# From the fourth pair on, the attention's inner product and the adapter's down projection become one product of rounded parts

## The chip, the cores and the metric

The kernel runs on one core of one Trainium2 chip. The metric is the device time of one execution in microseconds (us). The engines are named as in the profile: PE is TensorE, PEld its weight loads, DVE VectorE, ACT ScalarE, POOL GpSimd, SP the engine that only issues transfers here.

## The reference

The input `x` has 32 sequences of 128 tokens with 512 channels. Four residual layers follow each other, sequence by sequence:

```
# L0, pooled attention
attn_in = tanh(einsum('bsd,da->bsa', x, W1) + b1)          # 128 inner channels
scores  = einsum('bsa,a->bs', attn_in, v)
p       = softmax(where(mask[type of b], scores[:, None, :], -1e30))   # prefix, postfix or all but itself
x = x + einsum('bjl,bld->bjd', p, x) / count(mask)
# L1, adapter chosen per sequence
z = relu(x @ down_w[id] + down_b[id]);  y = x + z @ up_w[id] + up_b[id]
x = x + layernorm(y) * ln_g[id] + ln_b[id]
# L2, a reaction and diffusion step: second differences along channels and tokens, and zR * x * (1 - x)
x = x + du_dt(x)
# L3, MLP 512 -> 2048 -> 512 with exact gelu, the last 128 outputs by an expert chosen per sequence
x = x + concat(h @ W2 + b2, h @ We[expert] + be[expert])
```

All arrays are float32. The down projection is linear, so the kernel applies it to `x` before the attention mixes the tokens: `z` comes from the mixed `x @ down_w`.

## The kernel before

The 32 sequences go in 16 pairs; a pair has 256 tokens. `step(p, front)` is written once for each engine. In it, pair p goes through the MLP while the pair behind it, s = p + 1, goes through the first three layers, the "front". An order written out by hand ties both together: the MLP's hidden layer has 16 blocks of 128 units, and the loop `for t in range(HC)` runs over these blocks; `STEADY` (line 30) and `LOADS` (line 32) say at which t each piece of the front is issued. Every engine executes its own instructions strictly in the order in which they are written, and waits on semaphores hold up all that stands behind them on the same engine.

At each t PE runs `mlp_in(p, t)` (line 1080, twelve products of 128x256), then the pieces of `front_piece` (line 1262) for that t, then `mlp_out(p, t - 1)` (line 1102, six products of 128x512). Where full float32 precision would be slow, operands are split into a rounded part and the rest ("hi" and "lo", type fp32r), and three products hi·hi, hi·lo, lo·hi are summed. ACT applies gelu (`hidden`, line 565) and rounds, DVE takes the rest (`hidden`, line 823). For t below 4 (`HI_FROM`) DVE rounds h as well.

The pieces that the change touches, for pairs from s = 3 on (`SPLIT_HID_FROM`, 13 pairs):

- t = 0: the inner product of the attention for both sequences at once, with the weights stationary: twelve products of 128x256 (line 1275), result 128 inner channels x 256 tokens in `sc`. ACT adds the bias and takes tanh (`attention_in`, line 575). DVE writes the mask's penalties in six operations (`penalties`, line 834).
- t = 1: one float32 product with `vrep`, in which v is repeated, gives the scores of all keys in every row (`score`, line 1140). DVE adds the penalties and takes the maximum (`scores`, line 855), ACT takes both exponentials (line 582) and rounds x of the first sequence (`split_x`, line 592).
- t = 2: DVE finishes the softmax of both sequences (`soft`, line 870). PE projects the first sequence down in float32 (`project`, line 1162), ACT copies it to `th`.
- t = 3: x of the second sequence is split. t = 4: the first softmax is transposed (`turn_weights`), copied and rounded by ACT.
- t = 5: PE mixes the projected tokens (`mix_projected`, line 1172, which waits for that copy), forms the pooled sum in three rounded products, and projects the second sequence.
- The down weights come into the single buffer `dw_sb`: for the second sequence at t = 3, for the first one of the next pair at t = 6, each after the projection before it. The up weights come to `uw_sb`.
- At the end of a step ACT and DVE split `xT` of the next pair, both sequences in one operation each (lines 644 and 1066).
- At even t ACT and DVE split the experts' weights of two blocks (`split_experts_hi`, line 561, `split_experts_lo`, line 796).

Of the kernel before, what the change touches and what calls it, by code (L numbers as in the profile page):

```python
# [32 lines left out]
LOADS = dict(down=(3, 6), lnb=(6, 9), up=(6, 9), ub=(8, 10), gain=(9, 11), shift=(9, 11), xT=7, x=14)  # L33
# [19 lines left out]
MASK_OPS, LAP_OPS = 8, 12  # L53
VREP_OPS, TAB_OPS = 10, 20
# [22 lines left out]
def build(nc, x, xT, ids, kept_src, once_src, l0_w1, dw, uw, ub, lng, lnb,  # L77
          w1, w2, b2, we, be, out):
    with ExitStack() as ctx:
# [13 lines left out]
        shapes = dict(w1=[P, DC, HID], w2e=[P, HC, W2C], l0_w1=[P, DC, P])  # L93
        with ExitStack() as loaded:
            w1_raw, w2e_raw, l0_w1_raw = (loaded.enter_context(nc.sbuf_tensor(f"{n}_raw", shape, F32))
                                                  for n, shape in shapes.items())
        w1_lo, w2e_lo, l0_w1_lo = (sb(f"{n}_lo", shape, F32R) for n, shape in shapes.items())
        w1_hi, w2e_hi, l0_w1_hi = (sb(f"{n}_hi", shapes[n], F32R) for n in ("w1", "w2e", "l0_w1"))
# [18 lines left out]
        xT_hi, xT_lo = (a[:, :].rearrange("p (c n) -> p c n", c=DC) for a in scratch)  # L117
# [7 lines left out]
        dw_sb = sb("dw_sb", [P, DC, P])  # L125
        uw_sb = sb("uw_sb", [P, D])

        def adapter(k):

            spare = res[:, 0, :].rearrange("p (c n) -> p c n", c=DC)  # L130
            if isinstance(k, int) and k in (1, 3):
                return spare, (res[:, 1, :] if k == 1 else uw_sb[:, :])
            return dw_sb[:, :, :], uw_sb[:, :]
# [30 lines left out]
        before = sb("before", [P, P], BF16)  # L164

        kept = sb("kept", [P, HC + 2 + 3 * NSEQ])
# [11 lines left out]
        half = sb("half", [P, 1])  # L178
        unread = sb("unread", [P, 1])
        nmax = sb("nmax", [P, 2])  # L180
        esum = sb("esum", [P, 2])
        den = sb("den", [P, 2])
        rden = sb("rden", [P, 2])
        stats = sb("stats", [P, 2, 6])
        mv = sb("mv", [P, 2, 2])
        vpe = sb("vpe", [P, 2])
        rstd = sb("rstd", [P, 2])
# [49 lines left out]
        zT_done, z_made, up_done = sem("zT_done"), sem("z_made"), sem("up_done")  # L237
        xT_hi_made, xT_lo_made = sem("xT_hi_made"), sem("xT_lo_made")
# [19 lines left out]
        def _(sp):  # L258
# [25 lines left out]
            def load_down(e, j, k):  # L284
                sp.dma_start(adapter(k)[0], dw[bass.ds(e, 1)].rearrange("a (c p) n -> p (a c) n", p=P)).then_inc(dw_in[j], 16)

            def load_up(e, j, k):
                sp.dma_start(adapter(k)[1], uw[bass.ds(e, 1)].rearrange("a p n -> p (a n)")).then_inc(uw_in[j], 16)
# [48 lines left out]
            def load_front(t, s, j, e, at):  # L337

                k = 2 * s + j
                if t == LOADS["down"][at]:  # L340
                    sp.wait_ge(u_done, k)
                    load_down(e, j, k)
                load_rest(t, s, j, e, at)

            def load_rest(t, s, j, e, at):
# [4 lines left out]
                if t == LOADS["up"][at]:  # L350
                    if isinstance(s, int) and s + j <= SPLIT_FROM:
                        sp.wait_ge(up_done, k)
                    else:
                        sp.wait_ge(wide_lo_made[1 - j], 2 * (s + j - SPLIT_FROM))
                    load_up(e, j, k)
# [7 lines left out]
            def opening():  # L363
# [4 lines left out]
                sp.dma_start(kept[:, :], kept_src).then_inc(kept_in, 16)  # L368
# [29 lines left out]
                sp.wait_ge(up_done, 1)  # L398
# [12 lines left out]
            def step(p, front):  # L411
# [5 lines left out]
                if front:  # L417
                    es_next = [index(1, 2 * s + j) for j in range(2)]
                    e1 = index(0, 2 * s + 1)
                if more:  # L420
                    e2 = index(0, 2 * s + 2)
                for t in range(HC):
# [8 lines left out]
                    if front and t == 4:  # L431
                        load_expert_bias(es_next, s)
                    if front and not first:
# [29 lines left out]
        def _(pool):  # L463
# [7 lines left out]
            def masks():  # L471
                fill(ident[:, :], 0.0)
                fill(after[:, :], 0.0)
                fill(before[:, :], 0.0)
                fill(half[:, :], -0.5)
                fill(lap, 0.0)
                pool.memset(ones_row, 1.0).then_inc(ones_set, 1)
                pool.wait_ge(masks_made, 5)
                mark(ident[:, :], 1.0, 0, 1, -1, ALU.not_equal)
                mark(after[:, :], 1.0, 0, 1, -1, ALU.is_ge)  # L480
                mark(before[:, :], 1.0, 0, -1, 1, ALU.is_ge)
                mark(lap, 1.0, -1, 1, -1, ALU.not_equal)
                pool.wait_ge(masks_made, 9)
                mark(lap, 1.0, 1, 1, -1, ALU.not_equal)
                pool.wait_ge(masks_made, 10)
# [22 lines left out]
            def root(s, j):  # L508
                pool.wait_ge(vpe_made, 2 * s + j + 1)
                pool.tensor_tensor(rstd[:, j:j + 1], vpe[:, j:j + 1], half[:, :], ALU.pow).then_inc(rstd_made, 1)  # L510
# [39 lines left out]
        def _(act):  # L550
# [40 lines left out]

            def split_x(s, j):
# [20 lines left out]
            def split_up(s, j):  # L613
# [3 lines left out]
                act.copy(wide_hi[j], adapter(2 * s + j)[1]).then_inc(wide_hi_made[j], 1)  # L617
# [26 lines left out]
            def split_xT(s):  # L644

                act.wait_ge(x3_made, 2 * s)
                act.wait_ge(xT_in, 16 * s)
                act.copy(xT_hi, xT_v).then_inc(xT_hi_made, 1)

            def opening():  # L650
# [6 lines left out]
                act.wait_ge(masks_made, 4)  # L657
                act.activation(rden[:, 0:1], half[:, :], ACT.Tanh)
# [20 lines left out]
                act.activation(unread[:, :], half[:, :], ACT.Gelu)  # L679
# [8 lines left out]
            def step(p, front):  # L688
                s = p + 1
                more = front and not (isinstance(s, int) and s == NPAIR - 1)  # L690
                first = isinstance(p, int) and p == 0
                for t in range(HC):
# [3 lines left out]
                    if front and not first and t == 0:  # L696
                        attention_in(s)
                    if front and not first and t == 1:
                        exponentials(s)
                    for j in range(2 if front else 0):  # L700
                        if t == STEADY["split_x"][j] and not first:
                            split_x(s, j)
                        if t == STEADY["u"][j] and not first:
# [17 lines left out]
                    if not first and experts_at(t, SPLIT_EXPERTS):  # L721
                        ahead, c = experts_at(t, SPLIT_EXPERTS)
                        if front or not ahead:
                            split_experts_hi(p + ahead, c)
                if front:
# [16 lines left out]
        def _(dve):  # L742
# [8 lines left out]
            def setup():  # L751
# [4 lines left out]
                table(dve.tensor_reduce(rows[:, 1:2], before[:, :], AX.X, ALU.add))  # L756
                table(dve.tensor_scalar(rows, rows, -1.0, float(P), ALU.mult, ALU.add))
# [4 lines left out]
                table(dve.tensor_tensor(cp[:, 2, :], cp[:, 0, :], cp[:, 1, :], ALU.add))  # L762
                table(dve.tensor_scalar(cp[:, 2, :], cp[:, 2, :], -1.0, NEG, ALU.mult, ALU.add))

# [69 lines left out]
            def penalties(s, steps=(0, 1, 2)):  # L834
# [7 lines left out]
                for j in range(2 if 0 in steps else 0):  # L842
                    k = 2 * s + j
                    dve.tensor_scalar(pens[:, j, :], after[:, :], cp[:, 0, bass.ds(k, 1)], None,
                                      ALU.mult).then_inc(pen_made, 1)
                for m, mask in ((1, before), (2, ident)):
                    if m not in steps:
                        continue
                    for j in range(2):
                        k = 2 * s + j  # L850
                        dve.wait_ge(pen_made, 6 * s + 2 * m + j - 1)
                        dve.scalar_tensor_tensor(pens[:, j, :], mask[:, :], cp[:, m, bass.ds(k, 1)], pens[:, j, :],
                                                 ALU.mult, ALU.add).then_inc(pen_made, 1)
# [525 lines left out]
```

## Time and profile before

| | |
|---|---|
| median of 3 runs | 874.35 us (874.23 to 874.72) |
| the profiled execution | 874.66 us, of which the profile's span is 872.8 us |
| PE busy | 866.5 us (99%) |
| PE weight loads | 780.3 us (89%) |
| DVE | 621.3 us (71%) |
| ACT | 464.2 us (53%) |
| POOL | 112.6 us (13%) |

The busy time of an engine is a sum over the whole span. One execution of the loop body (one step) takes 53.1 us. Matmuls overlap in the profile: their recorded durations are longer than the distance between their starts, and the distance is what one costs.

### The profile page before, as it was taken

What the parts mean: (1) busy time and instruction counts of PE and PEld (TensorE: products, weight loads), DVE (VectorE), ACT (ScalarE), POOL (GpSimd) and SP (SyncE); (2) the same over time, 40 slices, a digit from 0 to 9 for tenths busy, and PEclk for the clock granted to TensorE, in tenths of its full rate; (3) what the DMA queues carried; (4) which work ended last, traced back from release to release, by engine and by line L of the source; (5) the groups of instructions that cost most, each with busy time, mean ns of one, the idle gap of its engine ahead of it and who ended that gap; (6) DMA issues with size and microseconds to landing.
All of it is one profiled execution on the core that took longest, in us unless ns stands there. A gap on an engine that the chain in (4) does not pass through costs nothing.

```text
span 872.8 us, 18906 instructions
## 1 busy us (share of the span) xinstructions
PE 866.5 (99%) x5524; PEld 780.3 (89%) x5524; DVE 621.3 (71%) x1299; ACT 464.2 (53%) x990; POOL 112.6 (13%) x161
## 2 busy tenths in 40 slices
PE   9999999999999999999999999999999999999998
PEld 6888999999899999999999999999999999998997
DVE  6889577776867868687685777768778686776721
ACT  2865546455555654646555465555555546455432
POOL 4030111110111100111001111001111001110100
PEclk9999999999999999999999999999999999999999
DMA  8985453644636345363544536445363453633300
GB/s 283 332 280 169 120 153 115 171 132 126 161 108 198 103 139 157 115 191 103 148 145 128 161 113 167 135 126 150 112 198 101 140 164 111 186 107 109 100 2 24
DMA packets 145512, 126.21 MB, mean 145 GB/s; under 512 B 12552, under 2 KB 113544, under 8 KB 145486
## 3 DMA queue, kind: packets, MB, share of 16 engines
q1 hardware_dynamic: 144798, 125.61, 48.0%
q10 hardware_dynamic: 688, 0.30, 0.1%
q8 instruction: 11, 0.18, 0.1%
q14 instruction: 15, 0.12, 0.0%
HBM read 101.75 MB, written 8.39 MB: 126 GB/s over the span
## 4 chain that ended last, share of the span: by engine, by line
PE 98%; DVE 1%; ACT 0%; issue 0%; DVEq 0%; ACTq 0%
PE h_ps L1098 42%; PE acc L1131 27%; PE acc L1136 13%; PE turn L1164 3%; PE sc L1275 2%; PE sc L1154 1%; PE wide L1184 1%; PE sc L1175 1%; PE wide L1192 1%; PE turn L1192 1%; PE wide L1194 1%; PE turn L1194 1%; PE turn L1196 1%; PE wide L1196 1%; PE turn L1184 1%; PE small L1217 1%
## 5 line engine op out<-in xcount | busy, mean ns | idle before, releaser
L571 ACT ACTIVATE h_hi<-h_ps,kept 128x256 fp32r<-128x256 f32 x196 | 93.4, 476 | 293.7 <-PE h_ps L1098 293.7
L831 DVE TENSOR_TENSOR h_lo<-h_ps,h_hi 128x256 fp32r<-128x256 f32 x256 | 108.0, 422 | 173.7 <-ACT h_ps L573 171.7
L1131 PE MATMUL acc<-w2e_hi,h_hi 128*128 128x512 f32 x510 | 211.8, 415 | 0.0
L1131 PE MATMUL acc<-w2e_lo,h_hi 128*128 128x512 f32 x510 | 201.1, 394 | 0.0
L1098 PEld LDWEIGHTS h_ps<-x3T_hi,w_hi 128*128 128x128 f32 x1024 | 155.7, 189 | 19.9
L1098 PE MATMUL h_ps<-x3T_hi,w_lo 128*128 128x256 f32 x1024 | 164.5, 283 | 0.0
L1098 PE MATMUL h_ps<-x3T_lo,w_hi 128*128 128x256 f32 x1024 | 164.5, 283 | 0.0
L1098 PE MATMUL h_ps<-x3T_hi,w_hi 128*128 128x256 f32 x1024 | 163.1, 282 | 0.0
L1136 PE MATMUL acc<-w2e_hi,h_lo 128*128 128x512 f32 x510 | 158.4, 391 | 0.0
L573 ACT ACTIVATE h_ps<-h_ps,kept 128x256 f32<-128x256 f32 x256 | 114.7, 448 | 54.6 <-PE h_ps L1098 48.1
L1098 PEld LDWEIGHTS h_ps<-x3T_lo,w_hi 128*128 128x128 f32 x1024 | 141.0, 191 | 0.0
L1098 PEld LDWEIGHTS h_ps<-x3T_hi,w_lo 128*128 128x128 f32 x1024 | 140.7, 191 | 0.1
L1136 PEld LDWEIGHTS acc<-w2e_hi,h_lo 128*128 128x128 f32 x510 | 95.6, 188 | 22.6 <-DVE h_lo L831 0.6
L798 DVE TENSOR_TENSOR w2e_lo<-w2e_raw,w2e_hi 128x512 fp32r<-128x512 f32 x120 | 106.0, 884 | 6.3 <-ACT w2e_hi L563 6.2
L1131 PEld LDWEIGHTS acc<-w2e_lo,h_hi 128*128 128x128 f32 x510 | 96.6, 189 | 13.8 <-issue 0.7
L1131 PEld LDWEIGHTS acc<-w2e_hi,h_hi 128*128 128x128 f32 x510 | 96.4, 189 | 13.2 <-issue 0.7
L525 POOL TENSOR_TENSOR res<-x,b_sb 128x384 f32<-128x384 f32 x32 | 33.4, 1044 | 323.1 <-DMA out_x<-res 303.9
L563 ACT CAST w2e_hi<-w2e_raw 128x512 fp32r<-128x512 f32 x120 | 74.4, 621 | 0.0
L510 POOL TENSOR_TENSOR rstd<-vpe,half 128x1 f32<-128x1 f32 x32 | 18.8, 588 | 309.4 <-DVE vpe L921 309.4
L514 POOL TENSOR_TENSOR ya<-xt 128x510 f32<-128x510 f32 x31 | 32.2, 1037 | 82.8 <-DVE xt L935 82.8
L803 DVE TENSOR_TENSOR scratch<-xt,scratch 128x512 fp32r<-128x512 f32 x28 | 27.9, 998 | 20.4 <-ACT scratch L596 20.4
L829 DVE CAST h_hi<-h_ps 128x256 fp32r<-128x256 f32 x60 | 25.2, 420 | 10.2 <-ACT h_ps L573 10.2
(197 smaller groups left out, 1013.6 us busy)
## 6 DMA issues: line engine op xcount, KB each, us to landing
w2e_raw<-in_we SPq DMA_DIRECT2D x256, 128.0 KB, 2.2
scratch<-xt SPq DMA_DIRECT2D x60, 224.0 KB, 3.5
xt<-in_x SPq DMA_DIRECT2D x16, 512.0 KB, 3.6
out_x<-res SPq DMA_DIRECT2D x32, 256.0 KB, 2.1
lnb_sb<-in_lnb SPq DMA_DIRECT2D x31, 256.0 KB, 4.3
uw_sb<-in_uw SPq DMA_DIRECT2D x31, 256.0 KB, 4.6
lng_sb<-in_lng SPq DMA_DIRECT2D x31, 256.0 KB, 4.2
dw_sb<-in_dw SPq DMA_DIRECT2D x30, 256.0 KB, 3.5
```

The lines of the kernel that those rows point to most:

```text
L514: pool.tensor_tensor(ya[:, j, 1:D - 1], xt[:, j, 0:D - 2], xt[:, j, 2:D], ALU.add).then_inc(nb_made, 1)
L525: pool.tensor_tensor(res[:, j, 0:SH], x3[:, j, 0:SH], b2_sb[:, :], ALU.add).then_inc(res_made, 1)
L563: act.copy(experts_of(w2e_hi, c), experts_of(w2e_raw, c)).then_inc(e_hi_made, 1)
L571: act.activation(h_hi[:, t % 2, :], h_slot(t), ACT.Gelu, bias=b1_sb[:, t:t + 1]).then_inc(hi_by_act, 1)
L573: act.activation(h_slot(t), h_slot(t), ACT.Gelu, bias=b1_sb[:, t:t + 1]).then_inc(gelu_made, 1)
L798: dve.tensor_tensor(experts_of(w2e_lo, c), experts_of(w2e_raw, c), experts_of(w2e_hi, c).bitcast(F32), ALU.subtract).then_inc(e_lo_made, 1)
L803: dve.tensor_tensor(wide_lo[j], source, wide_hi[j].bitcast(F32), ALU.subtract).then_inc(wide_lo_made[j], 1)
L831: dve.tensor_tensor(h_lo[:, t % 2, :], h_slot(t), h_hi[:, t % 2, :].bitcast(F32), ALU.subtract).then_inc(h_lo_made, 1)
L1098: last = pe.matmul(h_slot(t), w[:, c, t * P:(t + 1) * P], v[:, c, :], start=(c == 0 and i == 0), stop=(c == DC - 1 and i == 2))
L1131: pe.matmul(acc[j][:, :], h_hi[:, t % 2, j * P:(j + 1) * P], w[:, t, cols], start=(t == 0 and i == 0), stop=False)
L1136: last = pe.matmul(acc[j][:, :], h_lo[:, t % 2, j * P:(j + 1) * P], w2e_hi[:, t, cols], start=False, stop=(t == HC - 1))
L1164: last = pe.matmul(dst, xT_of(s)[:, c, j * P:(j + 1) * P], adapter(2 * s + j)[0][:, c, :], start=(c == 0), stop=(c == DC - 1))
```

## The change

For pairs s >= 3 (`late`), sequence by sequence:

- `inner_and_project(s, j)`: xT of one sequence is stationary, and the moving operand is 256 columns wide: the attention's W1 and the adapter's down weights side by side, both as rounded parts (`both_hi`, `both_lo`). Twelve products give 128 tokens x (128 inner channels + 128 projected). It stands at t = 0 for the first sequence and at t = 3 for the second. It replaces the inner product of t = 0 and both float32 projections.
- ACT copies the projected half, DVE adds b1 (a row repeated over partitions), ACT takes tanh, DVE multiplies by v and sums over the channels. PE turns the resulting column into rows of keys by a transpose (`late_score`), at t = 1 and t = 4, in place of the float32 product with `vrep`. Scores, exponential and softmax go by sequence as well.
- The down weights must now be split before PE uses them (`split_down`): for the second sequence at t = 2, for the first one of the next pair at t = 14. Their transfer for the second sequence is issued at t = 1 instead of t = 3.
- x of the sequences is split at t = 1 and 4 instead of 1 and 3. xT is split in two halves.
- The up weights are loaded into `ya` at t = 0 and 2; SP reads one more index in each step (`e0`).
- The mask's penalties take four DVE operations instead of six; the array `before` is gone, and small arrays are packed together.

```diff
+LATE = dict(inner=(0, 3), scores=(1, 4), soft=(2, 5), split_x=(1, 4), down=2, down_next=14)
-LOADS = dict(down=(3, 6), lnb=(6, 9), up=(6, 9), ub=(8, 10), gain=(9, 11), shift=(9, 11), xT=7, x=14)
+LOADS = dict(down=(3, 6), lnb=(6, 9), up=(0, 2), ub=(8, 10), gain=(9, 11), shift=(9, 11), xT=7, x=14)
...
 # SP
-                if t == LOADS["down"][at]:
+                if t == (1 if at == 0 and not (isinstance(s, int) and s < SPLIT_HID_FROM) else LOADS["down"][at]):
                     sp.wait_ge(u_done, k)
                     load_down(e, j, k)
...
+                    e0 = index(0, 2 * s)
...
+                    for j in range(2 if front else 0):
+                        if t == LOADS["up"][j] and not (first and j == 0):
+                            sp.wait_ge(x3_made, 2 * s)
+                            load_up(e1 if j else e0, j, 2 * s + j)
...
 # ACT
+            def split_down(s, j):
+                act.wait_ge(dw_in[j], 16 * (s + 1))
+                act.copy(dw_hi, dw_sb).then_inc(dw_hi_made, 1)
+            def keep_projected(s, j):
+                act.wait_ge(u_done, 2 * s + j + 1)
+                act.wait_ge(zT_done, 2 * s)
+                act.copy(th_of(j), sc[:, 0, P:2 * P]).then_inc(u_copied, 1)
+            def inner_tanh(s, j):
+                act.wait_ge(biased_made, 2 * (s - SPLIT_HID_FROM) + j + 1)
+                act.activation(sc[:, 0, 0:P], sc[:, 0, 0:P], ACT.Tanh).then_inc(tanh_made, 1)
+            def exponential(s, j):
+                act.wait_ge(nmax_made, 2 * s - 2 + j)
+                act.activation(prob[:, j, :], prob[:, j, :], ACT.Exp, bias=nmax[:, j:j + 1],
+                               accum_out=esum[:, j:j + 1]).then_inc(exp_made, 1)
...
                     hidden(p, t)
+                    for j in range(2 if front and late else 0):
+                        if t == LATE["inner"][j]:
+                            keep_projected(s, j)
+                            inner_tanh(s, j)
+                        if t == LATE["scores"][j]:
+                            exponential(s, j)
+                    if front and late and t == LATE["down"]:
+                        split_down(s, 1)
...
+                        if t == (LATE if late else STEADY)["split_x"][j] and not first:
                             split_x(s, j)
...
 # DVE
+            def split_down(s, j):
+                n = 2 * (s - SPLIT_HID_FROM) + j + 1
+                dve.wait_ge(dw_hi_made, n)
+                dve.tensor_tensor(dw_lo, dw_sb, dw_hi.bitcast(F32), ALU.subtract).then_inc(dw_lo_made, 1)
...
+            def weigh(s, j):
+                dve.tensor_tensor(sc[:, 0, 0:P], sc[:, 0, 0:P], vrep[:, :], ALU.mult).then_inc(weighed_made, 1)
...
+                dve.tensor_reduce(score_of[:, j:j + 1], sc[:, 0, 0:P], AX.X, ALU.add).then_inc(summed_made, 1)
...
+                    if front and late and t == LATE["soft"][1]:
+                        late_soft(s, 1)
...
                     hidden(p, t)
+                    if front and late and t == LATE["inner"][0]:
+                        add_inner_bias(s, 0)
...
+                    if front and late and t == LATE["inner"][0]:
+                        weigh(s, 0)
+                    if front and late and t == LATE["scores"][0]:
+                        late_scores(s, 0)
+                    if front and late and t == LATE["soft"][0]:
+                        late_soft(s, 0)
+                    if front and late and t == LATE["down"]:
+                        split_down(s, 1)
+                    if front and late and t == LATE["inner"][1]:
+                        add_inner_bias(s, 1)
+                        weigh(s, 1)
+                    if front and late and t == LATE["scores"][1]:
+                        late_scores(s, 1)
...
 # PE
+            def inner_and_project(s, j):
+                n = 2 * (s - SPLIT_HID_FROM) + j + 1
+                pe.wait_ge(l0_lo_made, 1)
+                pe.wait_ge(xT_lo_made, n)
+                pe.wait_ge(dw_lo_made, n)
+                if j == 1:
+                    pe.wait_ge(u_copied, 2 * s + 1)
+                    pe.wait_ge(ms_made, 2 * s - 4)
+                for c in range(DC):
+                    for i, (v, w) in enumerate(((xT_hi, both_hi), (xT_hi, both_lo), (xT_lo, both_hi))):
+                        last = pe.matmul(sc[:, 0, :], v[j][:, c, :], w[:, c, :], start=(c == 0 and i == 0),
+                                         stop=(c == DC - 1 and i == 2))
+                last.then_inc(u_done, 1)
+            def late_score(s, j):
+                pe.wait_ge(summed_made, 2 * (s - SPLIT_HID_FROM) + j + 1)
+                pe.wait_ge(u_copied, 2 * s + j + 1)
+                pe.transpose(sc[:, 1, j * P:(j + 1) * P], score_of[:, j:j + 1].to_broadcast([P, P]),
+                             ident[:, :]).then_inc(sc_done, 1)
```

On PE `inner_and_project(s, 1)` stands between `mlp_in(p, 3)` and `mlp_out(p, 2)`; `late_score(s, 0)` stands behind `mlp_out(p, 0)`, and `late_score(s, 1)` behind `mlp_in(p, 4)`.

## Rows read from the trace of the kernel before

**Rows 1.** The page: busy time of PE, and PE and its granted clock in 40 slices.
```profile
PE 866.5 (99%) x5524; PEld 780.3 (89%) x5524; DVE 621.3 (71%) x1299; ACT 464.2 (53%) x990; POOL 112.6 (13%) x161
...
PEclk9999999999999999999999999999999999999999
```
**Rows 2.** One step: length, then busy us (and count) by engine, granted clock, DMA share.
```profile
400.73:453.84 53.11, 53.11 (x346) 48.37 (x345) 38.71 (x82) 28.72 (x62) 6.44 (x8) 1.00 0.48 141
```
**Rows 3.** Timeline of PE, same step: start us, length us, what, count.
```profile
400.73 0.46 PE L1275 MATMUL sc<-scratch,l_w_hi 128*128 128x256 f32 x2
...
402.21 0.64 PE L1098 MATMUL h_ps<-x3T_hi,w_hi 128*128 128x256 f32 x4
...
405.47 0.63 PE L1098 MATMUL h_ps<-x3T_hi,w_hi 128*128 128x256 f32 x4
...
406.89 1.06 PE L1164 MATMUL turn<-dw_sb,xT_raw 128*128 128x128 f32 x8
...
409.17 0.65 PE L1098 MATMUL h_ps<-x3T_hi,w_hi 128*128 128x256 f32 x4
...
412.00 0.64 PE L1098 MATMUL h_ps<-x3T_hi,w_hi 128*128 128x256 f32 x4
...
413.44 0.27 PE L1170 MATMUL small<-ident,prob 128*128 128x128 f32 x1
...
414.93 0.64 PE L1098 MATMUL h_ps<-x3T_hi,w_hi 128*128 128x256 f32 x4
```
**Rows 4.** Groups of PE: the inner product's hi parts, eight in each late pair.
```profile
L1275 PE MATMUL sc<-scratch,l_w_hi 128*128 128x256 f32 x104 | 19.9, 289 | 0.0
```
**Rows 5.** Timeline of ACT, same step, with idle time and its releaser in brackets.
```profile
402.62 0.48 ACT L580 ACTIVATE th<-sc,kept 128x256 f32<-128x256 f32 x1 [1.24 <-PE sc L1275]
...
404.32 1.28 ACT L589 ACT_TABLE_LOAD   x1
406.49 0.40 ACT L589 ACTIVATE prob<-prob,nmax 128x128 f32<-128x128 f32 x1 [0.89 <-DVE nmax L868]
...
407.28 0.60 ACT L596 CAST scratch<-xt 128x512 fp32r<-128x512 f32 x1
407.90 1.28 ACT L573 ACT_TABLE_LOAD   x1
409.19 0.45 ACT L573 ACTIVATE h_ps<-h_ps,kept 128x256 f32<-128x256 f32 x1
...
414.51 0.27 ACT L607 COPY prob<-small 128x128 f32<-128x128 f32 x1
```
**Rows 6.** Timeline of DVE, same step.
```profile
403.08 0.67 DVE L852 SCALAR_TENSOR_TENSOR prob<-before,cp,prob 128x128 f32<-128x128 bf16 x2
...
406.03 0.42 DVE L868 TENSOR_REDUCE nmax<-prob 128x2 f32<-128x256 f32 x1
...
409.68 0.42 DVE L829 CAST h_hi<-h_ps 128x256 fp32r<-128x256 f32 x1 [0.39 <-ACT h_ps L573]
...
410.86 0.61 DVE L889 SCALAR_TENSOR_TENSOR prob<-prob,rden,ident 128x128 f32<-128x128 f32 x2
411.39 0.68 DVE L798 TENSOR_TENSOR w2e_lo<-w2e_raw,w2e_hi 128x512 fp32r<-128x512 f32 x1
...
414.62 0.42 DVE L831 TENSOR_TENSOR h_lo<-h_ps,h_hi 128x256 fp32r<-128x256 f32 x1 [1.15 <-ACT h_ps L573]
...
418.50 0.28 DVE L807 TENSOR_TENSOR side_lo<-sc,side_hi 128x128 fp32r<-128x128 f32 x1
```
**Rows 7.** Timeline of SP's queue around the step's start: DMA issues.
```profile
397.57 0.93 SPq L322 DMA_DIRECT2D w2e_raw<-in_we  x2
403.28 1.00 SPq L335 DMA_DIRECT2D out_x<-res  x2
404.58 5.86 SPq L322 DMA_DIRECT2D w2e_raw<-in_we  x4
```
**Rows 8.** The tile of the down weights: time from issue to landing.
```profile
DMA to landing us min/median/max: 2.7/3.5/5.9
```

More of the change, by code:

```diff
@@ L677, in opening @@
                 exponentials(1)
-                act.activation(unread[:, :], half[:, :], ACT.Gelu)
+                act.activation(unread, half, ACT.Gelu)
                 split_turned(0, 0)
@@ L724, in step @@
                             split_experts_hi(p + ahead, c)
+                    if more and not first and t == LATE["down_next"]:
+                        split_down(s + 1, 0)
                 if front:
@@ L843, in penalties @@
                     k = 2 * s + j
[L844 to L853, printed above, removed]
+                    dve.tensor_scalar(pens[:, j, :], after[:, :], cp[:, 0, bass.ds(k, 1)], cp[:, 1, bass.ds(k, 1)],
+                                      ALU.mult, ALU.add).then_inc(pen_made, 1)
+                for j in range(2 if 1 in steps else 0):
+                    k = 2 * s + j
+                    dve.wait_ge(pen_made, 4 * s + j + 1)
+                    dve.scalar_tensor_tensor(pens[:, j, :], ident[:, :], cp[:, 2, bass.ds(k, 1)], pens[:, j, :],
+                                             ALU.mult, ALU.add).then_inc(pen_made, 1)
             def scores(s):
@@ L1014, in step @@
                 first = isinstance(p, int) and p == 0
+                late = not (isinstance(s, int) and s < SPLIT_HID_FROM)
                 for t in range(HC):
@@ L1031, in step @@
                         k = 2 * s + j
-                        if t == STEADY["split_x"][j] and not first:
+                        if t == (LATE if late else STEADY)["split_x"][j] and not first:
                             split_wide_lo(xt[:, j, :], j, 2 * (s - SPLIT_FROM) + 1)
@@ L1278, in front_piece @@
-                if t == 1 and not (isinstance(p, int) and p == 0):
+                if t == 1 and not late and not (isinstance(p, int) and p == 0):
                     score(s)
+                if late and t == LATE["inner"][1]:
+                    inner_and_project(s, 1)
+                if late and t == LATE["scores"][1]:
+                    late_score(s, 1)
                 for j in range(2):
                     k = 2 * s + j
-                    if t == STEADY["u"][j] and not (isinstance(p, int) and p == 0):
+                    if t == STEADY["u"][j] and not late and not (isinstance(p, int) and p == 0):
@@ L1320, in step @@
                         mlp_out(p, t - 1)
+                    if front and t == LATE["scores"][0] and not (isinstance(s, int) and s < SPLIT_HID_FROM):
+                        late_score(s, 0)
                     if front and t == HC - 1:
```

186 lines of the change are left out of this document (104 added, 82 removed).

## The prediction

> **What bounds the kernel now.** I read the page's busy times first, then one step by windows, then the timelines of PE, ACT, DVE and SP in that step. PE is busy 99% of the span at the full granted clock [rows 1], and in one step of 53.11 us it is busy 53.11 us [rows 2]: it never waits. So two things alone can change the time: what PE is given to do, and whether PE is made to wait, since it has no idle time in which a wait could hide. DVE (38.7 of 53.1 us) and ACT (28.7) have room on average [rows 2]; what matters is when each finishes a piece. I call 400.73, where the front's first product starts, zero (Z), and the late pairs are 104/8 = 13 [rows 4].
>
> **PE's own work.** Costs are distances of starts [rows 3]. A t with no front piece (t = 3): 412.00 - 409.17 = 2.83. The inner product at t = 0: 402.21 - 400.73 = 1.48. The score at t = 1: 405.47 - 402.21 - 2.83 = 0.43. A projection at t = 2: 409.17 - 405.47 - 2.83 = 0.87. A transpose at t = 4: 414.93 - 412.00 - 2.83 = 0.10. Per late pair the change removes the score and two projections (0.43 + 2 x 0.87 = 2.17) and adds twelve products of the shape of the inner product (1.48) and two transposes (0.20): 1.68. The combined product at t = 0 has the same number, shape and type as the one it replaces. Gain 0.49, say 0.5 us in a pair. Its bounds: the added product between twelve of `mlp_in`'s at 1.44 (406.89 - 405.47 is 1.42, rounded up) and 1.6, a transpose of a repeated column up to twice 0.10; so a gain of 0.2 to 0.55.
>
> **A new wait at t = 3.** `inner_and_project(s, 1)` waits for the split down weights of the second sequence, and both the transfer and the split can only begin after the same buffer was used at t = 0. Two chains lead to it.
>
> When PE arrives: `mlp_in(p, 3)` began at 409.17 and lasts 1.44, but the score and the projection ahead of it are gone and one transpose has come: 409.17 + 1.44 - 0.43 - 0.87 + 0.10 = 409.41, Z + 8.7 [rows 3].
>
> Chain by ACT and DVE. At t = 2 DVE runs `hidden(p, 2)`, then the softmax of the first sequence, then the split. `hidden(p, 2)` needs ACT's gelu, which today starts only at 409.19, since ACT stands in front of it with the exponentials (from 406.49), the rounding of x (407.28) and the load of gelu's table (407.90, 1.28 us) [rows 5]. DVE follows at 409.68 and is through the softmax of both sequences at 411.39 [rows 6]. What shifts: the maximum comes 0.1 to 0.3 later (before it DVE gets bias, product with v and a sum, 0.28 each, and 0.1 of waits between, 0.94; it loses the two operations with `before`, 0.67, and 0.1 to 0.2 by the half-size score operations; half-size xT splits start it 0.1 to 0.2 later) [rows 6]. I take 0.2. One exponential instead of two saves 407.28 - 406.49 = 0.79 / 2 = 0.4 [rows 5]; one softmax scaling instead of two saves 0.27, rather less than half of the 0.61 [rows 6]. So DVE starts the split at 411.39 + 0.2 - 0.4 - 0.27 = 410.92, needs 0.68 (as the split of the same size at 411.39) and 0.05 of semaphore: 411.65.
>
> Chain by transfer. SP issues the last of the old step's loads to 398.50 and the first store at 403.28 [rows 7]: 4.78 us in which it reads six indices, 0.8 each. A seventh index (0.8) and the load of up weights (0.4) now stand before it. From 403.28 to 404.58 it issues two stores (1.30), then two expert loads (0.97), then the down weights: 403.28 + 1.2 + 1.30 + 0.97 = 406.75. Landing takes a median 3.5 [rows 8]: 410.25. ACT rounds (0.61), DVE takes the rest (0.68), with two semaphores of 0.05: 411.64. ACT is free by then (its gelu would start at 408.99).
>
> Both chains end at 411.65, PE is there at 409.41: a wait of 2.24. Two chains that end together are late together more often than one, so I take 2.3. Bounds: 1.9 (SP as today, DVE with no shift and a shorter split, 0.6) and 4.6 (landing at its maximum 5.9 instead of 3.5). Behind this wait stand `mlp_out(p, 2)` and all further matmuls; none of it comes back, since PE has no idle time later in the step.
>
> **A new wait at t = 5.** The second exponential now stands at t = 4, between the two gelus of t = 4 and the copy of the first transposed softmax, for which `mix_projected(s, 0)` at t = 5 waits. Today ACT starts this copy at 414.51, 1.07 after PE ended `mlp_in(p, 4)` (413.44) [rows 3, 5]. New before it: the load of the exponential's table, 1.28 (it needs no maximum, as at 404.32, where it starts long before the one of 406.45 is there); the exponential, 0.40; the rounding of x of the second sequence, moved from t = 3, 0.62 from start to start (407.90 - 407.28) [rows 5]. The maximum itself is there in time: DVE's h_lo at 414.62, 0.36, then an addition and a maximum of 128x128 at 0.33 each give 415.65, the table 415.79 [rows 6]. So the copy ends at 414.51 + 1.28 + 0.40 + 0.62 + 0.27 = 417.08, PE sees it at 417.13. PE itself, in the same count, ends `mlp_in(p, 5)` at 414.93 + 1.44 + 0.10 for the second transpose = 416.47. Wait 0.66. Bounds: 0.3 and 1.2, the upper if the maximum or the rounding of the pooled weights (0.27) comes late too. The gelu of t = 5 then needs its table again (1.28), but its h is wanted at t = 6, 2.9 us later, and that hides it.
>
> **What stays hidden.** The column sum for `late_score(s, 0)`: the product ends at 402.21, ACT copies from 402.62 (as tanh today, [rows 5]), then bias 0.28, the four remaining penalties about 1.0, product and sum 0.6: near 404.8, against PE at 400.73 + 1.48 + 2.83 = 405.04. The slack is 0.2, and a miss of 0.3 would only make the wait at t = 3 shorter by as much, unless DVE is late by it as well. For `late_score(s, 1)` the same chain without penalties has 2.8 us (one `mlp_out` and one `mlp_in`) for some 1.9. The split at t = 14 falls where DVE must deliver h_lo within the next 2.83 us; I cost it at nothing, and at up to 0.3 if the cover fails. Up weights come earlier than today. The opening loses a few small operations of POOL and DVE that PE does not wait for: nothing.
>
> A rule of the Trainium skill speaks against this change more strongly than my rows: ScalarE: Activation LUTs, What ACT_TABLE_LOAD costs, says that a switch to another set costs the load of 1283 ns and a drain of about 1380 ns. The row shows the load (1.28) and the next activation 0.01 behind its end, and no drain before it (the rounding of x started at 407.28 and took 0.60, the load began at 407.90). By the rule both waits would be 1.38 longer, and the time 942; by the row they are as above. What the same page calls the remedy, batching by set, is what the change gives up: it goes from two switches in a step to four.
>
> **Sum.** Per late pair: 2.3 + 0.66 - 0.5 = 2.46; over 13 pairs +32.0 us. On the profiled execution (874.66, its span 872.8 and 1.9 around it) that is 906.7. It lies 0.3 above the median of 874.35, so I predict 906.3, rounded to 906.
>
> **Rivals.**
> *Faster, neither wait:* PE's count alone decides, 874.35 - 13 x 0.5 = 868. For it: both engines have room on average. Against it: the order on DVE and ACT is fixed, and the rows leave 2.2 us lacking at t = 3. It decides if gelu of t = 2 and the down weights come 2.3 us earlier. Chance 0.10.
> *Only the first wait:* if the table load does not delay t = 5: 874.35 + 13 x 1.8 = 898. Only the second: 874.35 + 13 x 0.16 = 876. Chance 0.08 for the first, 0.03 for the second.
> *The transfer is late:* stores, up weights and experts are in the queues ahead of the down weights; with 5.9 to landing the wait is 4.6 and the time 874.35 + 13 x 4.76 = 936. Against it: that is the longest of all its landings, and half of them take 3.5 or less. Chance 0.07.
> *The granted clock falls:* it is at its upper level, 2.4 GHz, in all slices [rows 1], and PE has not waited in a step. If the waits took it to 1.2 GHz for the product and the t that follow (1.48 + 2.83 at double the time), 4.3 us in a pair would be added: 962. The rows show no fall to go by. Chance 0.02. The drain of the rule above, 942, gets 0.02.
>
> **How the numbers follow.** My forecast has 0.68; its own range, from 1.9 + 0.3 - 0.5 = 1.7 to 3.1 + 0.9 - 0.4 = 3.6 per pair, is 896 to 921. The range on record reaches down to 890, which takes in the first wait alone, and up to 922: outside are the faster rival, the second wait alone and the late ends, some 0.2. About 0.2% can be told from no change here. Faster 0.10; same 0.02 (part of the second wait alone, or a smaller pair of waits that eats the gain); slower 0.88.
>
> **What would show it.** In the new profile PE's busy time is about 6 us lower (13 x 0.5) while its idle time rises from nothing to some 38: 30 before the first weight load or matmul of the combined product of t = 3, released by DVE's split of the down weights; 8.6 before the mix into `sc` (L1175 today), released by ACT's copy. ACT has 27 loads of each table instead of 14. The step takes 55.6 us instead of 53.1. I am wrong if the wait at t = 3 is under 1 us, if PE waits elsewhere (the score's transposes above all), or if the granted clock leaves its upper level.

## The result and the profile after

The changed kernel takes 929.6 us (928.2 to 929.8, 4 runs) against 874.5: a ratio of 1.062, 95% interval 1.0597 to 1.0642. I had said 906 with a range of 890 to 922. It is slower, as forecast, but by 55 us instead of 32, outside the range. One run of a later kernel took 1060 us at a granted clock of 0.753 and is left out of its median.

The page of the changed kernel: busy time, the chain that ended last, and the combined products of the hi parts (busy us, mean ns, then idle time of PE before it).

```profile
PE 881.1 (95%) x5472; PEld 786.4 (85%) x5472; DVE 660.2 (71%) x1437; ACT 513.6 (55%) x1068; POOL 108.8 (12%) x159
...
PE 93%; issue 4%; DMA 1%; DVE 1%; SPq 0%; ACT 0%; DVEq 0%
...
L1368 PE MATMUL sc<-l_dw_hi,scratch 128*128 128x256 f32 x208 | 48.4, 315 | 39.7 <-issue 39.7
```

PE, which waited nowhere in a step before [rows 2], is at 95%, and 39.7 us of idle time stand before the combined product. But its busy time has risen too, from 866.5 to 881.1, although it has less to do. Both are seen in one pair. Windows of the changed kernel, from the start of the front (653.94) on; the last numbers are granted clock, DMA share, GB/s:

```profile
653.94:662.56 8.62, 8.62 (x63) 7.95 (x61) 6.43 (x20) 5.71 (x11) 0.53 (x1) 1.00 0.48 143
662.56:665.60 3.04, 0.16 (x2) 0.00 (x0) 2.75 (x7) 1.64 (x4) 2.25 (x4) 1.00 0.64 203
...
667.30:668.70 1.40, 1.40 (x6) 1.11 (x5) 0.53 (x2) 0.53 (x2) 0.00 (x0) 0.51 0.11 27
668.70:670.00 1.30, 1.30 (x5) 1.01 (x4) 0.36 (x2) 0.00 (x0) 0.00 (x0) 0.50 0.00 0
670.00:671.00 1.00, 1.00 (x8) 1.00 (x7) 0.00 (x0) 0.00 (x0) 0.00 (x0) 0.63 0.00 0
671.00:672.00 1.00, 1.00 (x11) 1.00 (x10) 0.00 (x0) 0.11 (x1) 0.00 (x0) 1.00 0.00 0
```

PE waits over 3 us, starts again, and then has half its clock (0.50, that is 1.2 of 2.4 GHz) from 667.3 to some 670.7. Its timeline there (start us, length us, what, idle before it), which answers to [rows 3]:

```profile
661.13 0.64 PE L1193 MATMUL h_ps<-x3T_hi,w_hi 128*128 128x256 f32 x4
...
665.79 0.38 PE L1368 MATMUL sc<-l_dw_hi,scratch 128*128 128x256 f32 x1 [3.07 <-issue]
...
667.32 0.61 PE L1226 MATMUL acc<-w2e_hi,h_hi 128*128 128x512 f32 x1
667.73 0.63 PE L1226 MATMUL acc<-w2e_lo,h_hi 128*128 128x512 f32 x1
...
669.87 1.03 PE L1193 MATMUL h_ps<-x3T_hi,w_hi 128*128 128x256 f32 x4
...
671.69 0.27 PE L1376 MATMUL sc<-ident,few 128*128 128x128 f32 x1
...
673.30 0.65 PE L1193 MATMUL h_ps<-x3T_hi,w_hi 128*128 128x256 f32 x4
...
674.90 0.46 PE L1270 MATMUL sc<-prob,th 128*128 128x128 f32 x2
```

The products of 128x512 start 0.41 to 0.43 apart instead of 0.23, `mlp_out` takes 2.55 (669.87 - 667.32) instead of 1.38, `mlp_in` 1.82 instead of 1.44. The mix of t = 5 starts 1.60 behind 673.30, 0.16 more than the 1.44 of its predecessor. Two starts of the combined product, eleven late pairs apart, give the mean pair: (767.65 - 136.94) / 11 = 57.34 us, against 53.11 [rows 2].

```profile
136.94 0.28 PE L1368 MATMUL sc<-l_dw_hi,scratch 128*128 128x256 f32 x1
...
767.65 0.28 PE L1368 MATMUL sc<-l_dw_hi,scratch 128*128 128x256 f32 x1
```

The timeline of ACT in the same pair, against [rows 5]:

```profile
660.97 1.28 ACT L581 ACT_TABLE_LOAD   x1
662.27 0.45 ACT L581 ACTIVATE h_ps<-h_ps,kept 128x256 f32<-128x256 f32 x1
663.81 0.62 ACT L602 CAST l_dw_hi<-l_dw_raw 128x512 fp32r<-128x512 f32 x1 [1.09 <-DMA l_dw_raw<-in_dw]
...
672.86 1.28 ACT L615 ACT_TABLE_LOAD   x1
674.15 0.40 ACT L615 ACTIVATE prob<-prob,kept 128x128 f32<-128x128 f32 x1
...
674.56 0.24 ACT L633 COPY prob<-small 128x128 f32<-128x128 f32 x1
...
674.86 0.63 ACT L622 CAST scratch<-xt 128x512 fp32r<-128x512 f32 x1
```

DVE, against [rows 6]; then POOL beside it; then the issue of the down weights in SP's queue, against [rows 7]:

```profile
662.75 0.42 DVE L869 CAST h_hi<-h_ps 128x256 fp32r<-128x256 f32 x1 [1.07 <-ACT h_ps L581]
...
663.55 0.86 DVE L904 TENSOR_TENSOR kept<-kept,cnt 128x1 f32<-128x1 f32 x1
...
664.92 0.68 DVE L877 TENSOR_TENSOR l_dw_lo<-l_dw_raw,l_dw_hi 128x512 fp32r<-128x512 f32 x1
```
```profile
663.41 0.99 POOL L533 TENSOR_TENSOR res<-x,b_sb 128x384 f32<-128x384 f32 x1
```
```profile
660.14 0.38 SPq L290 DMA_DIRECT2D l_dw_raw<-in_dw  x1
```

The chain that I had forecast is the one seen: gelu behind a table load at 662.27, DVE's h, the softmax, the split of the down weights ending at 665.60, PE at 665.79. Within it one thing stands out: a DVE product of 128x1 takes 0.86 us. The kernel before has the same in another place, which I had not read: DVE's split of x took 1.38 us in the step of [rows 6], while POOL's sums ran from 407.72 on, and so in twelve of the thirteen late pairs. In the last pair POOL is not beside it:

```profile
407.91 1.38 DVE L803 TENSOR_TENSOR scratch<-xt,scratch 128x512 fp32r<-128x512 f32 x1 [1.46 <-ACT scratch L596]
...
779.62 0.69 DVE L803 TENSOR_TENSOR scratch<-xt,scratch 128x512 fp32r<-128x512 f32 x1 [1.45 <-ACT scratch L596]
```

The low clock does not follow every wait. The changed kernel has thirteen waits at t = 3, of 2.3 to 3.6 us. Behind nine of them the clock falls to 0.50, for some 3.4 us each and 6.8 in the first pair, where it fell while PE still waited. Behind four it stays at 1.00, two of them as long as the others (3.25 and 3.11). One of these, with the stretch behind it:

```profile
723.44 0.38 PE L1368 MATMUL sc<-l_dw_hi,scratch 128*128 128x256 f32 x1 [3.11 <-issue]
...
724.00:730.00 6.00, 6.00 (x41) 5.48 (x40) 2.41 (x8) 2.48 (x5) 0.00 (x0) 1.00 0.08 19
```

This pair takes 56.11 us from one front to the next, the pair of 653.94 takes 57.60.

### The profile page after: what moved, and what is told of

Its sections match the earlier page's. It is cut to its first block, busy times and chain, and to the rows that moved or that the text cites. A ratio compares the mean times of both kernels' runs of the same rounds, so it can differ in the third digit from the quotient of the medians.

```text
span 927.7 us, 19127 instructions
## 1 busy us (share of the span) xinstructions
PE 881.1 (95%) x5472; PEld 786.4 (85%) x5472; DVE 660.2 (71%) x1437; ACT 513.6 (55%) x1068; POOL 108.8 (12%) x159
## 4 chain that ended last, share of the span: by engine, by line
PE 93%; issue 4%; DMA 1%; DVE 1%; SPq 0%; ACT 0%; DVEq 0%
PE h_ps L1193 40%; PE acc L1226 26%; PE acc L1231 13%; PE sc L1368 5%; PE sc L1270 1%; PE wide L1279 1%; PE wide L1287 1%; PE wide L1289 1%; PE turn L1287 1%; PE turn L1289 1%; PE wide L1291 1%; PE turn L1291 1%; PE turn L1279 1%; DMA xT_raw<-in_ub 0%; DMA l_dw_raw<-in_dw 0%
## 5 line engine op out<-in xcount | busy, mean ns | idle before, releaser
L1226 PE MATMUL acc<-w2e_lo,h_hi 128*128 128x512 f32 x510 | 204.9, 402 | 0.0
L1193 PE MATMUL h_ps<-x3T_hi,w_hi 128*128 128x256 f32 x1024 | 165.4, 284 | 0.0
L1226 PEld LDWEIGHTS acc<-w2e_lo,h_hi 128*128 128x128 f32 x510 | 99.1, 194 | 14.5 <-issue 0.7
L1226 PEld LDWEIGHTS acc<-w2e_hi,h_hi 128*128 128x128 f32 x510 | 98.8, 194 | 13.8 <-issue 0.7
L1368 PE MATMUL sc<-l_dw_hi,scratch 128*128 128x256 f32 x208 | 48.4, 315 | 39.7 <-issue 39.7
L1368 PEld LDWEIGHTS sc<-l_dw_hi,scratch 128*128 128x128 f32 x208 | 38.3, 214 | 42.3 <-issue 42.3
L518 POOL TENSOR_TENSOR few<-few 128x1 f32<-128x1 f32 x32 | 18.8, 587 | 333.8 <-DVE few L995 333.8
```

What stands on the lines that cost most here:

```text
L518: pool.tensor_tensor(rstd[:, j:j + 1], vpe[:, j:j + 1], half, ALU.pow).then_inc(rstd_made, 1)
L1193: last = pe.matmul(h_slot(t), w[:, c, t * P:(t + 1) * P], v[:, c, :], start=(c == 0 and i == 0), stop=(c == DC - 1 and i == 2))
L1226: pe.matmul(acc[j][:, :], h_hi[:, t % 2, j * P:(j + 1) * P], w[:, t, cols], start=(t == 0 and i == 0), stop=False)
L1368: last = pe.matmul(sc[:, 0, :], v[j][:, c, :], w[:, c, :], start=(c == 0 and i == 0), stop=(c == DC - 1 and i == 2))
```

## The experiments

The theory after the result: all of the loss is the wait at t = 3, longer than forecast, and the low clock that it leaves behind. Rivals: the other new work costs PE as much once the wait no longer covers it; or what follows the wait is slow for a reason other than the clock.

**The wait removed at its cause.** For the second sequence the first one's split down weights are used: not loaded, not split, not waited for.

```diff
-                pe.wait_ge(dw_lo_made, n)
+                pe.wait_ge(dw_lo_made, s - SPLIT_HID_FROM + 1)
...
-                    if front and late and t == LATE["down"]:
-                        split_down(s, 1)
```

> From the fourth pair on the second sequence uses the first sequence's split down weights: its own are neither loaded nor split, and PE has nothing to wait for at t = 3. All products, transposes and table loads stay. Theory 1 (the whole loss is the wait of 3.05 us before the second combined product plus the matmuls at 1.2 GHz behind it, some 1.5 us in a pair): both go, 929.6 - 13 x 4.55 = 870, with an opening that may or may not lose its 1.8 us again; 868 to 876. Theory 2 (the other new work, table loads and score by sequence, costs PE as much as the wait does once the wait no longer covers it): 885 to 905.

Measured: 881.25 us (6 runs), ratio 1.0062 (1.0041 to 1.0082). 48 of the 55 us are gone, so the wait and what hangs on it are the loss, but not all of it, and 870 was missed by 11. The trace has 7.7 us of the rest as idle time before the transpose of the column sum:

```profile
L1373 PE MATMUL sc<-ident,few 128*128 128x128 f32 x26 | 7.7, 296 | 7.7 <-DVE few L890 7.7
```

With the wait at t = 3 gone, PE comes to t = 4 before DVE has the second column sum. The wait had covered this second one; theory 2 is right about that, in a smaller size than it gave, and 881 lies between the two forecasts.

**The wait filled.** Products into a free PSUM bank ahead of the second combined product, 24 or 12 of them.

```diff
+                for i in range(24 if j == 1 else 0):
+                    pe.matmul(wide[:, 0:TOK], w1_hi[:, i % DC, 0:P], x3T_hi[:, i % DC, :], start=True, stop=True)
                 pe.wait_ge(l0_lo_made, 1)
```

> The changed kernel with 24 products of 128x256 into a free PSUM bank ahead of the second combined product, 24 x 0.12 = 2.9 us in the place of the 3.05 us of waiting; the split weights come as late as before. Theory 1 (the wait moves the clock to 1.2 GHz, and that costs 1.5 us in a pair apart from the wait): granted clock back at 1.00, the wait shrinks to some 0.2, and 929.6 - 13 x 1.5 = 910. Theory 2 (what comes behind the wait is slow for another reason, say a queue filled anew, and the clock has no part in it): 929 to 931.

> The same with 12 products, 1.44 us, so that 1.6 us of waiting stay. Theory 1a (the clock falls after long waits only): granted clock 1.00, 910 as with 24. Theory 1b (the clock falls after any wait of over a us): 0.98 and 925 to 930. Theory 2: 929 to 931.

Measured: 914.7 us (914.3 to 915.9) with 24, 917.1 (914.4 to 918.9) with 12, which overlap. The groups with 24, then with 12, in the same columns:

```profile
L1370 PE MATMUL sc<-l_dw_hi,scratch 128*128 128x256 f32 x208 | 42.7, 288 | 2.0 <-issue 1.8
```
```profile
L1370 PE MATMUL sc<-l_dw_hi,scratch 128*128 128x256 f32 x208 | 43.0, 289 | 20.7 <-issue 20.7
```

The second combined product starts when it did, 11.8 us after the first (11.9 in the changed kernel), since the split weights come as late; only the work put in the gap differs. With 24 the clock stays at 1.00 behind every wait. So 929.6 - 914.7 = 14.9 us, 1.1 in a pair, were the clock's. The mean pair, from the same eleven pairs as above, is (753.67 - 136.97) / 11 = 56.06 instead of 57.34 us, 1.3 less:

```profile
136.97 0.28 PE L1370 MATMUL sc<-l_dw_hi,scratch 128*128 128x256 f32 x1
...
753.67 0.28 PE L1370 MATMUL sc<-l_dw_hi,scratch 128*128 128x256 f32 x1
```

With 12 a recorded wait of 20.7 / 13 = 1.6 us stays in each pair. Behind twelve of these thirteen waits the clock stays up, and they cost their own length. Behind one it falls all the same:

```profile
371.52 0.38 PE L1370 MATMUL sc<-l_dw_hi,scratch 128*128 128x256 f32 x1 [1.75 <-issue]
...
372.90:376.30 3.40, 3.40 (x12) 2.82 (x11) 0.89 (x3) 0.53 (x2) 0.00 (x0) 0.50 0.09 18
```

Theory 1a, that only long waits lower the clock, is therefore not right, and neither is 1b. In the two runs with 12 that took 918.5 and 918.9 us the clock is 0.994 over the span, against 0.998 and 0.996 in the other two. Longer waits are followed by the low level more often, but the length does not decide it alone. What does, these runs do not show.

**The split in time.** The second down weights are loaded at the end of the step before into `ya`'s second half, which is free then, rounded at t = 0, and split at t = 1.

```diff
+                        load_x_after(s + 1)
+                        if not first:
+                            e3 = index(0, 2 * s + 3)
+                            sp.dma_start(down_next, dw[bass.ds(e3, 1)]...).then_inc(dw_in[1], 16)
...
-                act.copy(dw_hi, dw_sb).then_inc(dw_hi_made, 1)
+                act.copy(dw_hi, down_next if j else dw_sb).then_inc(dw_hi_made, 1)
```

> The second sequence's down weights are loaded a step ahead into the free half of ya, rounded by ACT at t = 0 behind the first product, and the rest taken by DVE at t = 1 behind the first scores; the second up weights follow into the same place once they are split. The work is all there. Theory 1 (order of transfer and split is the cause): no wait before the second combined product; 870 if nothing else is late. I see one candidate: with DVE no further ahead than now, the second column sum is ready some 0.4 to 1.0 us after PE wants it at t = 4, which would give 875 to 883. Theory 2 (the chain by ACT's gelu and table loads, not the down weights, holds PE at t = 3): over 895.

Measured: 888.6 us (886.8 to 891.6), ratio 1.0154 (1.0121 to 1.0186), between the two forecasts. No idle time before the combined product, and again the transpose, by more than I had allowed. Its group, then one pair: DVE ahead of the second column sum, POOL beside it, and PE:

```profile
L1384 PE MATMUL sc<-ident,few 128*128 128x128 f32 x26 | 7.7, 296 | 14.7 <-DVE few L899 14.6
```
```profile
740.26 0.67 DVE L912 TENSOR_TENSOR kept<-kept,cnt 128x1 f32<-128x1 f32 x1
...
741.43 1.51 DVE L846 TENSOR_TENSOR w2e_lo<-w2e_raw,w2e_hi 128x512 fp32r<-128x512 f32 x1
...
744.26 0.30 DVE L896 TENSOR_TENSOR sc<-sc,vrep 128x128 f32<-128x128 f32 x1 [0.33 <-ACT sc L619]
```
```profile
741.29 1.10 POOL L541 TENSOR_TENSOR res<-x,b_sb 128x384 f32<-128x384 f32 x1
```
```profile
745.02 0.32 PE L1384 MATMUL sc<-ident,few 128*128 128x128 f32 x1 [1.33 <-DVE few L899]
```

What I had not allowed for is POOL again. The 128x1 product takes 0.67 instead of 0.15, and the rest of the experts' block 1.51 instead of 0.68, 1.35 us together. In the last pair, where this second operation takes 0.69, no idle time is recorded before the transpose. The wait for tanh, 0.33, is the smaller part.

**The order of t = 5.** ACT rounds the second sequence's x before it copies the first softmax's transpose.

```diff
                         if t == (LATE if late else STEADY)["split_x"][j] and not first:
                             split_x(s, j)
+                    for j in range(2 if front else 0):
...
                         if t == STEADY["pt"][j]:
                             copy_weights(s, j, at_of[0])
```

> The changed kernel with one order turned round on ACT at t = 4: the second sequence's x is rounded before the first softmax's transpose is copied, as the prediction had read the code. Theory 1 (the missing wait at t = 5 is only this order): the mix of t = 5 is released 0.62 us later, a wait of about 0.7 us stands before it, 929.6 + 13 x 0.55 = 937. Theory 2 (the copy is hidden at t = 5 either way): 929 to 931.

Measured: 940.65 us (939.7 to 943.9), 11 above the changed kernel; the loss in the trace is at the mix:

```profile
682.76 0.65 PE L1194 MATMUL h_ps<-x3T_hi,w_hi 128*128 128x256 f32 x4
...
684.89 0.46 PE L1271 MATMUL sc<-prob,th 128*128 128x128 f32 x2 [0.52 <-issue]
```

2.13 between the starts, 0.69 more than 1.44: nearly the 0.66 of the prediction, which belongs to this order and not to the change's. That accounts for 13 x 0.53 = 7 of the 11 us. The rest goes with the clock: it is 0.973 to 0.976 over the span in all four runs instead of 0.979 to 0.980, and in this trace it falls behind all thirteen waits at t = 3 instead of nine. Why one more wait of 0.7 us, 9 us behind the long one, goes with that stays open.

**POOL out of the way.** POOL's residual sums wait for the second column sum.

```diff
                 need(pool, stored, 32 * p)
+                if not (isinstance(p, int) and (p < 2 or p == NPAIR - 1)):
+                    pool.wait_ge(summed_made, 2 * (p + 1 - SPLIT_HID_FROM) + 2)
```

> The changed kernel with POOL's residual sums of t = 2 held back until the second column sum of t = 3 is made, so that they no longer run beside DVE's softmax and split. Theory 1 (DVE's 0.86 us for a 128x1 product is POOL's doing): that product takes 0.15 again, DVE starts the split when ACT has rounded, the wait shrinks by 0.3 to 0.5 us: 923 to 926, less still where the shorter wait lets the clock stay up. Theory 2 (the 0.86 has another cause): 929 to 931.

Measured: 924.3 us (922.8 to 926.2, three runs). The durations of the 128x1 product, here and before that in the changed kernel:

```profile
L907 DVE TENSOR_TENSOR kept<-kept,cnt x26: 149/150/155, 147.1 to 838.9; 128x1 f32<-128x1 f32 x26
```
```profile
L904 DVE TENSOR_TENSOR kept<-kept,cnt x26: 154/194/925, 146.8 to 845.8; 128x1 f32<-128x1 f32 x26
```

The 0.86 was POOL's doing: the DVE operation began at 663.55, 0.14 us after POOL's of 663.41, and ended with it. The Trainium skill has this (SBUF — State Buffer, SBUF: two separate sides): a DVE operation with two inputs in SBUF and a GpSimd operation that reads SBUF exclude each other for the length of an instruction. The rows agree: 0.86 beside POOL, 0.15 without it. Freeing DVE of it is worth 5.3 us, 0.4 in a pair and not 0.7, since ACT's rounding is next in the chain. In the profiled executions the second combined product comes 0.37 us earlier in the mean pair, and the clock falls behind eight waits instead of nine.

**Everything in time.** On the kernel with the early down weights: first the addition of b1 at t = 3 ahead of h; then also the experts' rest from t = 2 to the end of t = 3, and POOL held back.

```diff
+                    if front and late and t == LATE["inner"][1]:
+                        add_inner_bias(s, 1)
                     hidden(p, t)
...
+                    at = 2 if front and late and t == 3 else None if front and late and t == 2 else t
```

> The kernel with the early down weights (888.6) and DVE's addition of b1 at t = 3 ahead of that t's h instead of behind it, so that ACT's tanh lies beside h. Theory 1 (what PE waits for at t = 4 is DVE's queue before the second column sum): tanh's 0.3 us of waiting and no more leave the chain, 888.6 - 13 x 0.35 = 884. Theory 2 (the score's transpose waits for something off DVE): 888 to 890.

> As the last, and DVE's rest of two experts' blocks goes from t = 2 to the end of t = 3 (0.6 us off the chain), POOL's residual sums behind the second column sum (0.3 to 0.7 us off it). All work is there. Theory 1: PE waits nowhere in the front, its own saving of 0.5 us in a pair shows: 874.4 - 13 x 0.5 = 868 to 870, below the kernel before. Theory 2 (a further chain comes up behind, say h of t = 3 or the mix of t = 5): 872 to 882.

Measured: 883.9 us (881.8 to 887.6), then 871.3 (870.8 to 874.1), ratio 0.9948 (0.9931 to 0.9966). The first brought 4.7 us, for the 13 x 0.35 that tanh's wait had cost. With all three changes PE waits for no column sum, and the kernel is 0.5% faster than the kernel before the change. How the last 12.6 us divide between POOL and the experts' rest was not measured. The group of the transposes:

```profile
L1389 PE MATMUL sc<-ident,few 128*128 128x128 f32 x26 | 7.1, 273 | 0.0
```

**The copy ahead of the table.** Last, ACT at t = 4 copies the transpose before it loads the exponential's table.

```diff
                         if t == LATE["scores"][j]:
+                            if j == 1:
+                                copy_weights(s, 0, at_of[0])
+                                round_weights(s, 0)
                             exponential(s, j)
```

> The kernel with everything in time (871.3) and, on ACT at t = 4, the copy and the rounding of the first softmax's transpose ahead of the second exponential and its table load. Theory 1 (the mix at t = 5 starts 1.60 us after that t's products began instead of 1.44, since the copy comes behind table and exponential): the 0.16 us go, 871.3 - 13 x 0.16 = 869.2. Theory 2 (0.16 is hidden, or the later exponential holds up something else): 871 or more.

Measured: 868.5 us (867.8 to 872.8), ratio 0.9931 (0.9909 to 0.9952), the fastest of all. Its first combined products, twelve pairs apart, give (767.22 - 136.74) / 12 = 52.54 us for a pair. That is 0.25 less than in the kernel with everything in time (52.79), of which the earlier mix explains 0.16:

```profile
136.74 0.28 PE L1384 MATMUL sc<-l_dw_hi,scratch 128*128 128x256 f32 x1
...
767.22 0.28 PE L1384 MATMUL sc<-l_dw_hi,scratch 128*128 128x256 f32 x1
```

## Why the prediction was right and wrong

Per late pair, forecast against measured:

| step | forecast | measured |
|---|---|---|
| PE's own work | -0.5 | -0.57 (53.11 - 52.54, nothing waits) |
| wait at t = 3 | 2.3 | 3.2 (665.79 - 662.56) |
| wait at t = 5 | 0.66 | 0.16 |
| lower clock behind the wait | 0 | 1.3 (57.34 - 56.06, the filled kernel) |
| sum | 2.46 | 4.1, of 57.34 - 53.11 = 4.2 |

**PE's own work** was right but for a hair, 0.57 where my bounds ended at 0.55: PE stood at `mlp_in(p, 3)`'s end 8.62 us after the start of the front, where I had 8.68. The added product took 1.44, the lower of my bounds, and so did the one at t = 0, where the one that it replaces took 1.48.

**The wait at t = 3** had the right place, cause and chain, and the wrong size, 2.3 instead of 3.2. The issue of the transfer came 6.2 us after the front's start (forecast 6.0), gelu at 8.33 (forecast 8.26), DVE's h at 8.81 (8.75). What failed is the step "DVE is through the softmax": I took its durations over from the old pair, where POOL's residual sums ran earlier and stretched the split of x instead (1.38). In the new one these sums, which wait for the stores, came later, beside the softmax, and 0.15 became 0.86. DVE began the split 10.98 us after the front's start (forecast 10.19). The other 0.14 is the time from the split's end to PE's start, 0.19 (665.79 - 665.60) instead of 0.05. Taking POOL away then left the transfer and ACT's rounding as the next in the chain (ACT rounds at 9.87, forecast 9.5). The two chains lie within 0.4 us of each other.

**The wait at t = 5** failed in reading the code, not in a duration. I put the rounding of x ahead of the copy because both belong to t = 4; but the loop goes over the sequences outside and the pieces inside, so the first sequence's copy comes before the second one's rounding. With the order that I had assumed the trace has 0.69, with the real one 0.16.

**The clock** was the costliest miss: a term that I had put at nothing measured 1.1 us in a pair by the times of all runs, 1.3 in the profiled one. I had it as a rival with a chance of 0.02, since no row of the kernel before shows it below 1.00. It is 0.50 behind nine of the thirteen waits, for some 3.4 us behind eight of them. My price for it was too high, 4.3 us in a pair for doubling all that follows: the low level ended before the t did, so that it costs some 1.5 us where it comes (57.60 against 56.11), and it does not come in every pair. The Trainium skill states the mechanism (TensorE: Matmul & The Clock Gate, What's actually happening): the clock depends on how busy PE has been, and is 1.2 GHz when it is idle. The trace agrees on both levels. The kernel before, whose PE waits nowhere in a step, has no row that shows this.

**The range** did not hold either. I added its upper end up from 3.1 and 0.9, although my bounds for the two waits were 4.6 and 1.2. With these and the smallest gain, 0.2, it is 874.35 + 13 x 5.6 = 947, and the measured 929.6 lies inside, though the clock is no part of that sum.

**The drain** that the Trainium skill adds to a table load (ScalarE: Activation LUTs, What ACT_TABLE_LOAD costs), which would have made it 942, is absent after the change as before: the load of 660.97 ends at 662.25, gelu starts at 662.27. ACT has 27 loads of each table in the steps, as forecast (26 and 1 at the exponentials, 14 and 13 at the gelus).

**The opening** I had at nothing. It took 1.8 us more in the profiled execution. Nearly all of it is half the clock: the products of 18.67 to 22.16 took 3.49 us, those of 18.56 to 20.39 before took 1.83. A new wait of 0.8 us for the bias rows' transfer stands ahead of it, but PE had come earlier by nearly as much.

```profile
15.54 1.09 PE L1305 MATMUL wide<-xT_raw,w_raw 1*128 1x512 f32 x2 [0.77 <-DMA xT_raw<-in_ub]
```
```profile
18.70:20.50 1.80, 1.80 (x6) 1.43 (x6) 1.62 (x6) 0.00 (x0) 0.00 (x0) 0.53 1.10 315
```

The wait alone does not decide it. The kernel with the early down weights has the same wait (0.79) and keeps its clock in that stretch; the one with everything in time has no such wait and loses it:

```profile
18.70:22.40 3.70, 3.57 (x15) 2.55 (x15) 2.79 (x7) 1.55 (x3) 0.55 (x1) 1.00 1.10 333
```
```profile
18.70:22.40 3.70, 3.66 (x11) 2.63 (x10) 1.78 (x6) 0.67 (x2) 0.55 (x1) 0.59 1.09 325
```

Nor need it be the change's: the unchanged kernel in the later runs took up to 879.7 us, with a clock of 0.995 to 0.998 in most of its slower runs.

**The faster rival** was a real one, at 868 as worked out, and the last two experiments reach it: 871.3 and 868.5. What decided against it was what I had written, the point at which the down weights are split; moving that point, and the column sum that then came up, was enough. Some 0.1 us of 4.2 in a pair I can't assign; the wait at t = 3 varies from pair to pair.

## What to carry to other kernels

Where an engine is the bound and never idles, price a new wait at its length and add a price for the clock that may fall behind it; work put into the gap told the two apart in one run. Look at all the pairs before you call a wait long enough or too short: here waits of 3.1 us were without effect in some pairs, and one of 1.75 was not. When a wait goes, look for the one that it covered: here PE did not wait for the column sum at t = 4 in the changed kernel, and for 14.6 us once the first wait was gone. Take the order of instructions from the loops as they nest, not from the schedule's numbers, and before a short operation's duration is carried over, see what runs beside it on an engine that shares its port.

## What the runs showed of the hardware that I had not expected

- After a wait of PE of 3.07 us the granted clock was 0.50 from 667.3 to about 670.7, beginning 1.5 us after PE had started again. In other pairs it fell 0.2 to 1.5 us after the restart, once during the wait, and behind four of thirteen waits not at all, those of 3.25 and 3.11 us among them. With 12 fillers it fell behind one of thirteen waits of 1.6 us in the mean, with 24 behind none.
- A DVE product of 128x1 took 0.86 us beside a POOL addition and 0.15 without it; a DVE subtraction of 128x512 took 1.38 to 1.51 beside POOL and 0.68 to 0.69 without it.
- In the opening the clock fell to 0.53 from 18.7 to 22.4 us while PE's rows show it busy all the time. It fell there with the wait of 0.8 us ahead of it and without, and with the same wait it also stayed at 1.00. What brings it about is open.
